# Attention scores: the first two maxima from the stacked operands instead of masked ones

## The diff under test

No query is masked any more. All maxima come from the stacks, ten instead of eight stand ahead of the first step, and five of the eight value products come before the first of them; one each comes behind the second, sixth and seventh. The first key unit goes ahead of the first query unit. Each query unit has one more column, of the halo's position, so that the halo's query has no products of its own; VectorE's second part of the first query unit now waits for the copy of that column. The halo's scores stand behind the third maximum.

```diff
-MASKED = 2
-MASKED_TERMS = ((0, 0), (1, 0), (0, 1))
-VALUES_AFTER = {(-1, 2): 2, (-1, 3): 1, (-1, 5): 1, (-1, 7): 2, (-1, 8): 2}
+VALUES_AFTER = {(-1, 0): 5, (-1, 2): 1, (-1, 6): 1, (-1, 7): 1}
-UNITS = ((WQ, 0, 0, TQ), (WK, 0, 0, TQ), (WK, 0, TQ, T - TQ), (WK, 1, 0, T), (WQ, 1, 0, TQ))
-Q0, K0A, K0B, K1, Q1 = range(len(UNITS))
+UNITS = ((WK, 0, 0, TQ), (WQ, 0, 0, TQ), (WK, 0, TQ, T - TQ), (WK, 1, 0, T), (WQ, 1, 0, TQ))
+K0A, Q0, K0B, K1, Q1 = range(len(UNITS))
-AHEAD = 8
-DONE_BY = [AHEAD, 11, 14, 16, 18]
+AHEAD = 10
+DONE_BY = [AHEAD]
-HALO_TASKS = [((-1, GH), "halo_s", 0), ...
+HALO_TASKS = [((-1, 3), "halo_s", 0), ...
...
-        halo_q_bank = unit_bank[Q1][:, TQ:TQ + NC]
+        halo_q_bank = {u: unit_bank[u][:, TQ:TQ + 1] for u in (Q0, Q1)}
...
             xT_out(2)
+            first_part(K0A)
+            xT_out(3)
             first_part(Q0)
-            xT_out(3)
-            first_part(K0A)
+            nc.scalar.copy(halo_q[:, 0:1], halo_q_bank[Q0]).then_inc(halo_q_ready, 1)
+            whole_out(K0A)
+            first_part(K0B)
             whole_out(Q0)
-            first_part(K0B)
-            whole_out(K0A)
             whole_out(K0B)
             first_part(K1)
             first_part(Q1)
-            nc.scalar.copy(halo_q[:], halo_q_bank).then_inc(halo_q_ready, 1)
+            nc.scalar.copy(halo_q[:, 1:2], halo_q_bank[Q1]).then_inc(halo_q_ready, 1)
...
             shared("mT", 0)
+            shared("halo_s", 0)
             v_out(0)
             v_out(1)
-            shared("halo_s", 0)
...
+            second_part(K0A)
+            dve.wait_ge(halo_q_ready, 1)
             second_part(Q0)
-            second_part(K0A)
-            dve.wait_ge(part1_ready, Q0 + 1)
             dve.wait_ge(consts_loaded, 16)
-            masked_query(0)
             second_part(K0B)
-            masked_query(1)
             second_part(K1)
...
-                extra = 1 if u == Q1 and (tile + 1) * P == TQ else 0
+                extra = 1 if u in (Q0, Q1) and (tile + 1) * P == TQ else 0
...
-                if n < MASKED:
-                    pe.wait_ge(masked_ready, n + 1)
-                    for term, (a, b) in enumerate(MASKED_TERMS):
-                        last = mm(ps_mx[n % 2][:], q_masked[:, n, a, :], k_part[:, 0, b, :],
-                                  start=(term == 0), stop=(term == len(MASKED_TERMS) - 1))
-                    last.then_inc(mx_ready, 1)
-                    return
...
+            project(K0A, 0)
             project(Q0, 0)
-            project(K0A, 0)
-            project(Q0, 1)
+            project(K0A, 1)
             transpose_norm(2)
             transpose_norm(3)
-            project(K0A, 1)
+            project(Q0, 1)
             project(K0B, 2)
             project(K0B, 3)
-            halo_query(0)
...
+            values_after((-1, 0))
             for n in range(AHEAD):
                 scores_for_max(n)
```

More of the change, by code:

```diff
@@ L91 @@
                 + [((STEPS - 2, MIDDLE), "halo_col", 0)])
-HALO_TASKS = [((-1, GH), "halo_s", 0), ((0, END), "halo_pT", 0), ((1, MIDDLE), "halo_sums", 0),
+HALO_TASKS = [((-1, 3), "halo_s", 0), ((0, END), "halo_pT", 0), ((1, MIDDLE), "halo_sums", 0),
               ((2, MIDDLE), "halo_row", 0)]
@@ L139, in build @@
         q_stack, k_stack = sb("q_stack", [P, H, TQ], BF16), sb("k_stack", [P, H, T], BF16)
-        q_masked = sb("q_masked", [P, MASKED, 2, P], BF16)
         v_aug = sb("v_aug", [P, NT, H, VW])
@@ L202, in build @@
         v_full, v_ready = sem("v_full"), sem("v_ready")
-        masked_ready = sem("masked_ready")
         filled_max, filled = sems("filled_max", NC), sems("filled", NC)
@@ L535, in _ @@
             first_part(Q1)
-            nc.scalar.copy(halo_q[:], halo_q_bank).then_inc(halo_q_ready, 1)
+            nc.scalar.copy(halo_q[:, 1:2], halo_q_bank[Q1]).then_inc(halo_q_ready, 1)
             whole_out(K1)
             whole_out(Q1)
-            act.wait_ge(halo_q_ready, 1)
+            act.wait_ge(halo_q_ready, NC)
             act.wait_ge(consts_loaded, 16)
@@ L542, in _ @@
                 nc.scalar.activation(halo_q_heads[:, c, :], consts[:, MASK0:MASK0 + QUAD], ACT.Copy,
-                                     scale=halo_q[:, NC - 1 - c:NC - c]).then_inc(halo_heads_ready, 1)
+                                     scale=halo_q[:, c:c + 1]).then_inc(halo_heads_ready, 1)
             fill(nc.scalar, 1, False, 0, 1, filled_max_other[1])
@@ L613, in second_part @@
                                         ).then_inc(part1_ready, 1)
-            def masked_query(h):
-                nc.vector.tensor_scalar(q_masked[:, h], q_part[:, 0, 0:2, 0:P], consts[:, MASK0 + h:MASK0 + h + 1],
-                                        None, ALU.mult).then_inc(masked_ready, 1)
+            second_part(K0A)
+            dve.wait_ge(halo_q_ready, 1)
             second_part(Q0)
-            second_part(K0A)
-            dve.wait_ge(part1_ready, Q0 + 1)
             dve.wait_ge(consts_loaded, 16)
-            masked_query(0)
             second_part(K0B)
-            masked_query(1)
             second_part(K1)
@@ L774, in _ @@
                 if n == 0:
-                    dve.wait_ge(halo_q_ready, 1)
+                    dve.wait_ge(halo_q_ready, NC)
                     second_part(Q1)
@@ L863, in values @@
                     last.then_inc(v_full, 1)
[L865 to L869, removed]
             def stack_filled(c):
@@ L881, in scores_for_max @@
                     pe.wait_ge(unit_out, K0B + 1)
-                    pe.wait_ge(part1_ready, K0B + 1)
                 wait(pe, mx_reduced, n - 1)
-                if n < MASKED:
-                    pe.wait_ge(masked_ready, n + 1)
-                    for term, (a, b) in enumerate(MASKED_TERMS):
-                        last = mm(ps_mx[n % 2][:], q_masked[:, n, a, :], k_part[:, 0, b, :],
-                                  start=(term == 0), stop=(term == len(MASKED_TERMS) - 1))
-                    last.then_inc(mx_ready, 1)
-                    return
                 for c in range(NC):
-                    if n == max(GH * FIRST[c], MASKED):
+                    if n == GH * FIRST[c]:
                         pe.wait_ge(filled_max[c], 16 * 2 * (MAX_SLOTS - 1))
```

## What the kernel has to compute

```python
h = one_hot(token_ids) @ e                       # (4, 512, 256)
n = layernorm(h)
q, k, v = n @ Wq.T, n @ Wk.T, n @ Wv.T           # 16 heads of 16
attn = softmax(einsum('bqhd,bkhd->bhqk', q, k) / sqrt(256))
h = h + einsum('bhqk,bkhd->bqhd', attn, v)
n = layernorm(h)
prev = n shifted by one position (zeros first)
xr, xk = mu_r * n + (1 - mu_r) * prev, mu_k * n + (1 - mu_k) * prev
h = h + sigmoid(xr @ W_r) * (relu(xk @ W_k) ** 2 @ W_v)
```

## Where the time went without the edit

| | |
|---|---|
| time, median of 3 | 69.8 us (69.78 to 69.89) |
| profiled execution | 69.28 us, span 67.2 us |
| TensorE (PE) busy | 59.9 us, 89% |
| VectorE (DVE) busy | 46.5 us, 69% |
| ScalarE (ACT) busy | 34.3 us, 51% |
| GpSimd (POOL) busy | 30.5 us, 45% |
| chain that ended last | PE 61%, DVE 12%, issue 11% |

### Its profile

The page is one execution under the profiler, slowest core; times in us unless marked ns, Lnnn a source line. Parts: engine busy times, 40 slices in busy tenths (PEclk is TensorE's granted clock), DMA queues, the critical chain, the costliest instruction groups (busy, mean ns, idle before and its releaser), DMA issues.

```text
span 67.2 us, 1854 instructions; the slowest of 8 cores (66.8 to 67.3 us)
## 1 busy us (share of the span) xinstructions
PE 59.9 (89%) x710; PEld 44.1 (66%) x710; DVE 46.5 (69%) x118; ACT 34.3 (51%) x73; POOL 30.5 (45%) x63
## 2 busy tenths in 40 slices
PE   0899978999999999979999999999999997979930
PEld 0899956989963236555566666666678865858920
DVE  2290199439997696397785787877955858969760
ACT  0160146696364030696586897958778952330400
POOL 5388636428979960202020283838685364030000
PEclk9999999999999999999999999999999999999999
DMA  0688623204899995610441332200000000000022
GB/s 0 95 143 228 148 80 93 74 0 117 190 141 248 179 130 64 181 49 16 107 88 70 46 118 61 104 6 0 11 0 11 0 0 0 0 0 0 0 78 78
DMA packets 5194, 4.96 MB, mean 74 GB/s; under 512 B 978, under 2 KB 4210, under 8 KB 5186
## 3 DMA queue, kind: packets, MB, share of 16 engines
q1 hardware_dynamic: 4578, 3.81, 27.1%
q0 software_dynamic: 320, 0.85, 5.3%
q10 hardware_dynamic: 288, 0.20, 2.3%
HBM read 2.18 MB, written 0.26 MB: 36 GB/s over the span
## 4 chain that ended last, share of the span: by engine, by line
PE 61%; DVE 12%; issue 11%; POOL 4%; ACT 4%; DMA 2%; POOLq 1%; DVEq 0%; ACTq 0%
PE ps_st L920 11%; PE ps_mx L899 10%; PE ps_pv L940 7%; PE ps_st L860 5%; DVE neg_max L630 4%; ACT probs L560 3%; PE ps_st L851 3%; PE ps_mx L851 3%; DVE v_aug L595 3%; DMA id_i<-ids 2%; PE ps_st L841 2%; PE ps_mx L887 2%; PE ps_bg L962 2%; PE ps_bg L851 2%; POOL rden L410 2%
## 5 line engine op out<-in xcount | busy, mean ns | idle before, releaser
L630 DVE TENSOR_REDUCE neg_max<-ps_mx 128x1 f32<-128x512 f32 x32 | 20.8, 684 | 6.5 <-PE ps_mx L899 6.5
L560 ACT ACTIVATE probs<-ps_st 128x1024 f32<-128x1024 f32 x16 | 16.1, 1020 | 2.6 <-PE ps_st L920 2.1
L831 PE MATMUL ps_mx<-ident_b 128*128 128x128 bf16 x110 | 8.6, 253 | 2.4 <-POOL ident_b L327 1.9
L899 PE MATMUL ps_mx<-k_stack,q_stack 96*128 96x512 bf16 (+1 forms) x30 | 9.8, 382 | 0.6 <-DVE neg_max L630 0.4
L831 PEld LDWEIGHTS ps_mx<-ident_b 128*128 128x128 bf16 x110 | 8.2, 117 | 2.6 <-POOL ident_b L327 1.9
L920 PE MATMUL ps_st<-q_stack,k_stack 98*128 98x128 bf16 x128 | 9.6, 220 | 0.0
L920 PEld LDWEIGHTS ps_st<-q_stack,k_stack 98*128 98x128 bf16 x128 | 7.8, 99 | 1.8 <-issue 1.6
L365 POOL CAST m_part<-neg_max 128x4 bf16<-128x4 f32 x8 | 1.5, 186 | 14.6 <-DVE neg_max L630 14.6
L940 PE MATMUL ps_pv<-probs,v_aug 128*32 128x128 f32 x192 | 7.5, 278 | 0.1
L940 PEld LDWEIGHTS ps_pv<-probs,v_aug 128*32 128x32 f32 x192 | 4.6, 109 | 2.6 <-issue 2.0
L899 PEld LDWEIGHTS ps_mx<-k_stack,q_stack 96*128 96x128 bf16 (+1 forms) x30 | 2.8, 96 | 4.2 <-DVE neg_max L630 2.2
(11 more groups left out here) (147 smaller groups left out, 106.3 us busy)
## 6 DMA issues: line engine op xcount, KB each, us to landing
wT<-w SPq DMA_DIRECT2D x6, 256.0 KB, 2.7
k_stack<-k_part SPq DMA_DIRECT2D x9, 128.0 KB, 3.1
q_stack<-q_part SPq DMA_DIRECT2D x10, 64.0 KB, 3.0
k_stack<-k_part POOLq DMA_DIRECT2D x2, 128.0 KB, 3.4
k_stack<-k_part ACTq DMA_DIRECT2D x1, 128.0 KB, 5.6
q_stack<-mT SPq DMA_DIRECT2D x8, 2.0 KB
out<-y SPq DMA_DIRECT2D x1, 128.0 KB, 1.7
out<-y SPq DMA_DIRECT2D x2, 64.0 KB, 1.5
```

The source lines that it names most:

```text
L560: nc.scalar.activation(probs[:, first:first + PAIR].rearrange("p h t q -> p (h t q)"), ps_st[s % 2][:].rearrange("p h t q -> p (h t q)"), ...
L630: nc.vector.tensor_reduce(neg_max[:, n:n + 1], ps_mx[n % 2][:], AX.X, ALU.max, negate=True).then_inc(mx_reduced, 1)
L831: mm(bank[:, 0:P], ident_b[:], ident_b[:], start=True, stop=True)
L899: mm(ps_mx[n % 2][:], q_stack[0:rows, head, own(t)], k_stack[0:rows, head, :], start=True, stop=True).then_inc(mx_ready, 1)
```

## Forecast, written ahead of the run

TensorE's products, alternating with VectorE's maxima, were taken to stand on the chain between about 15 and 33 us; 0.9 us less work, nearly all given back, made +0.1 us: 69.9 us, range 69.3 to 70.5.

## Measured

Slower: a run takes 12.2% more time than it did.

The change made the kernel slower: 79.53 us median of six runs (78.18 to 80.42) against 69.94 us, ratio 1.122 (95% interval 1.110 to 1.134). The profiled execution took 78.89 us, its span is 77.1 us. Since the granted clock falls core by core here, the medians of this and of the experiments take in every execution, while the ratios leave those out in which one die was slower than the other.

The account below looks back on a forecast made before the run.

Parts of the forecast that it names:

- the saved work: TensorE, about 15 to 33 us: halo query's products (0.34) and two masked maxima (1.29) out, two stacked in, 0.9 us less.
- late copies at a price of half a microsecond: Slower case: first stacked scores wait for their copies until 21.2 us, everything behind moves half a microsecond, to 70.4; slower 0.40.
- a wait for the halo's query: TensorE and VectorE wait some 0.8 us after the third maximum for the halo's query and its scores.
- the one for the last key copy: Ahead of the first maximum: value products end at 20.5 us, stacks known full only by 20.95, so put at 20.7.
- The first stacked product: First maximum's product on TensorE, behind five value products of 0.43 us: 18.7 - 0.34 + 2.15 = 20.5, put at 20.7 us.
- The last key part: Copy into the stacks ahead of the first maximum: slightly later than before, stacks known to be full only by 20.95 us.
- Ten maxima: VectorE: first starts about 21.1 us; seven more at 0.63 us after the halo's wait end near 29.3, against 29.6 before.
- The first transposed scores: TensorE, behind group 0's transposed maxima, which come 1.7 us later: start near 28.7 us instead of 27.6.
- Group 1's maxima: Copied out near 30.3 us instead of 29.7, then about 2.2 us for their way into the stack.
- the third step: Starts at 32.5 us against 32.43 before; from there both kernels do the same.
- the second part of the last query unit: VectorE, right behind the first maximum: ends near 22.2 us instead of 20.4; the halo's query and scores hang behind it.

## Looking back

### Why the prediction was wrong

**The main cause is TensorE's clock.** It was predicted that the time would hardly move (69.9 us, range 69.3 to 70.5), with nearly all the saved work given back in waits. It rose to 79.5 us, since new waits of TensorE between 20 and 27 us put its granted clock from 1.00 to 0.50 on every core, for 10 to 20 us in the profiled execution (what mean clocks of 0.930 and 0.867 make of spans of 73.0 and 77.1 us). With these waits filled by 60 small products that compute nothing, the clock stayed at 1.00 on all cores, and the changed kernel took 71.24 us. So of 79.53 - 69.94 = 9.6 us about 8.1 are the clock's, and 71.24 - 69.75 = 1.5 us, in the comparison of that run, are the chain's (by the spans of the slowest cores in the profiled executions 69.4 - 67.3 = 2.1 us). That run was timed on another chip than the other experiments; on theirs, with 46 small products that left 0.8 us of the waits unfilled, 22 of 48 cores kept the clock and had spans of 68.6 to 69.8 us, where the changed kernel alone had 72.6 to 77.1 us in its profiled execution.

The forecast gave slower the largest chance (0.40), but for late copies at a price of half a microsecond, and it had no term for the clock. What it argued from can account for at most the 1.5 us; that the likeliest way also came out at 9.6 us is luck.

**The step that failed: a wait was priced at its own length.** The forecast had a wait for the halo's query of "some 0.8 us", and the trace has 0.82 us. For the first of the new waits, the one for the last key copy, the sum had 0.2 us (20.5 to 20.7), and the eight cores have 0.85 to 0.98. Above all the forecast took the durations of all products behind from the kernel before, as if they were fixed. They doubled nearly: eight transposed scores 0.97 instead of 0.55 us, sixteen products of the halo's sums 1.85 instead of 1.00. That waits alone do this was shown the other way round: the kernel before, all its products kept and two waits of 1.06 and 1.32 us added, took 75.87 us, and its clock fell on 13 of 16 cores, to 0.50 on the seven of them in the profiled execution. On the one core of the profiled execution that kept its clock, the same waits cost 2 us of span (69.1 against 67.0).

The Trainium skill, in "TensorE: Matmul & The Clock Gate", section "HAM oscillation — how this bites in real kernels", says that waits for a DMA between short groups of products put TensorE back to its half rate, and that the next group then starts slow. The waits in the kernel that it tells of are longer, some 3 to 5 us. The trace agrees in kind and goes further: 0.93 us for the key copies, 0.82 us for the halo's query, and 0.50 behind them on the slowest core. The same page, section "What's actually happening", has two states, 1.2 and 2.4 GHz; the rows here show these two, 0.50 and 1.00.

**No single wait is to blame.** With VectorE's second part of the last query unit ahead of the first maximum, the halo's wait was gone and the clock still fell on 48 of 48 cores. With the wait for the copies filled alone it fell on 32 of 32. With three waits filled and 0.56 us left as the longest between the maxima, it fell on 26 of 48. VectorE's wait isn't needed either: on three of the eight cores in the profiled execution of the changed kernel the clock was down before that wait began, after 0.85 to 0.93 us for the copies and 0.82 us for the halo's query. In the kernel before with two waits added it fell on two cores of the profiled execution within the second wait, some 0.3 to 0.6 us after it began. The forecast ascribed nothing to the sum of such waits.

**The terms at a full clock were too small as well.** They are read from the run whose waits were filled and whose clock stayed up.
- The first stacked product was put at 20.7 us; it stands at 21.72, behind 0.89 us of small products that fill the wait for the copies, about as long as that wait was without them (0.85 to 0.98 us on the eight cores). The last key part was to be copied "slightly later"; the first copies start at 15.79 us instead of 14.47 in the slowest core's trace of the change, 0.35 of it since that core began later (its first transposition stands at 10.94 instead of 10.59). The halo's column makes the first query unit's second tile wait for the third tile of the input, and the copies' queue takes that unit first. The last key copy then took 4.09 to 4.21 us on the eight cores.
- Ten maxima were to end near 29.3 us, one behind the other; they end near 31.4 (29.46 us plus three fifths of 3.27). A microsecond is the late first product; the rest is that VectorE waits for TensorE twice more (0.71 and 0.26 us) beside the 0.83 us for the halo, as TensorE works through products of other kinds in program order between two maxima.
- The first transposed scores were put 1.1 us later than before, at 28.7, though the maxima that they wait for were put 1.7 us later; no row shows where the difference would go. They began at 30.63 us against 27.64 before.
- Group 1's maxima were to be copied out near 30.3 us, and the third step to begin at 32.5; the copy began at 32.14 and the step at 34.48, against 32.43 before. So more than the saved work was given back even at a full clock.

**What held:** the saved work on TensorE (0.9 us) didn't reach the end, and the second part of the last query unit, standing right behind a later first maximum, delayed the halo's scores. The way to a slower time that was named was the first stacked scores waiting for their copies until 21.2 us, at a price of half a microsecond. The place is right, as the copies landed at 20.87 to 21.93 us on the eight cores; the price was too small.

**Open:** whether narrow products made the clock fall more readily. The small products that filled waits are full ones, so those runs don't separate the two. The run with waits added to the kernel before shows only that the loss of the masked products isn't needed for it. Open too is why some cores kept the clock with the same waits: 22 of 48 with three waits filled, 3 of 16 with two waits added to the kernel before.

### What to carry to other kernels

Where TensorE bounds a kernel, products that bridge a wait for copies are worth more than their time on the chain: here 1.3 us of masked products went, the value products put in their place ended 0.85 to 0.98 us before the first stacked product could begin, and with the waits that followed some 8 us were lost to the half clock. Before work is taken out of such a place, ask what TensorE will do in the time that becomes free, add up the waits that come to stand near each other, and look at the granted clock by core in the first trace. If the gap can't be closed, fill it with products that nobody reads, and compare.

### What the hardware showed that was not expected

- Waits of a microsecond and less were enough. In the traces of the changed kernel none of TensorE's waits between 20 us and the fall was longer than 1.02 us, and in its six executions the clock fell on all 48 cores.
- Once down it stayed down under load: on the slowest core TensorE was busy for 17.93 of 18.90 us at 0.50 between 25.0 and 43.9 us, and its clock came back only near 45 us.
- Eight cores with the same program part ways: with three waits filled, four cores of one execution ran at 1.00 (69.0 to 69.8 us) and four fell (74.6 to 75.0 us), though the tenth maximum's product, near which the clock fell, begins 8.5 us behind the first maximum's on all eight.
